# Value matmuls in fours, evenly placed attention steps, and closing steps inside the second wide layer

**Trace summary.** How to read it: one execution, slowest core, us unless ns; L and a number is a source line. 1 busy time by engine, 2 the same in 40 slices (tenths; PEclk the granted TensorE clock), 3 DMA queues, 4 the chain that set the end, 5 groups by cost and what they waited for, 6 DMA issues and landing times.

```text
span 3318.8 us, 45127 instructions; the slowest of 8 cores (3310.9 to 3318.8 us)
## 1 busy us (share of the span) xinstructions
PE 3163.9 (95%) x16199; PEld 1393.5 (42%) x16514; DVE 1102.2 (33%) x1592; ACT 1577.6 (48%) x1746; POOL 177.4 (5%) x226
## 2 busy tenths in 40 slices
PE   5999999999999999999999999999999999999998
PEld 2554544444444443433333443333333344444443
DVE  2476621333333214444444214455455421000001
ACT  2354434666665236666666136776776523000000
POOL 2332300000000000000000000000000000000000
PEclk8999999999999999999999999999999999999999
DMA  9343264444335543334334643344432344444443
GB/s 212 116 127 95 72 222 152 140 148 157 140 140 179 189 152 134 140 135 138 134 133 150 210 154 108 131 143 139 139 135 102 115 165 152 152 153 152 152 152 127
DMA packets 84517, 480.28 MB, mean 145 GB/s; under 512 B 8528, under 2 KB 16976, under 8 KB 36688
## 3 DMA queue, kind: packets, MB, share of 16 engines
q1 hardware_dynamic: 59376, 394.53, 35.3%
q0 software_dynamic: 24928, 82.84, 8.2%
HBM read 454.27 MB, written 29.36 MB: 146 GB/s over the span
## 4 chain that ended last, share of the span: by engine, by line
PE 80%; ACT 12%; issue 4%; DVE 2%; DMA 1%; DVEq 1%; another core or an unknown queue 0%; ACTq 0%; POOL 0%; POOLq 0%
PE pf L545 44%; PE psc L524 13%; ACT ptb L820 5%; ACT L820 4%; PE psc L380 4%; PE pav L398 4%; PE psc L567 3%; PE pf L567 3%; PE pf L474 2%; PE pf L489 2%; DMA wqk_bf<-wqk 1%; PE pk L489 1%; PE pf L482 1%; ACT abuf L876 1%; ACT bbuf L876 1%
## 5 line engine op out<-in xcount | busy, mean ns | idle before, releaser
L545 PE MATMUL pf<-bbuf,wring 128*128 128x512 bf16 x3988 | 899.7, 379 | 8.0 <-issue 3.5
L545 PE MATMUL pf<-abuf,wring 128*128 128x512 bf16 x3991 | 899.8, 379 | 7.9 <-issue 3.3
L644 DVE TENSOR_TENSOR sacc<-sacc,ptb 128x1024 f32<-128x1024 f32 (+3 forms) x576 | 604.9, 1050 | 506.5 <-ACT ptb L820 462.9
L820 ACT ACTIVATE ptb<-psc,mbp 128x1024 bf16<-128x1024 f32 (+3 forms) x640 | 594.5, 984 | 73.7 <-PE psc L380 50.3
L545 PEld LDWEIGHTS pf<-abuf,wring 128*128 128x128 bf16 x4096 | 389.2, 98 | 500.7 <-issue 49.9
L545 PEld LDWEIGHTS pf<-bbuf,wring 128*128 128x128 bf16 x4096 | 388.9, 98 | 499.7 <-issue 49.4
L876 ACT ACT_TABLE_LOAD x193 | 247.6, 1283 | 559.4 <-PE pf L545 559.4
L524 PE MATMUL psc<-xn_fm,wring 128*128 128x512 bf16 x2006 | 440.3, 379 | 6.4 <-DVE ytmp L701 3.1
L524 PEld LDWEIGHTS psc<-xn_fm,wring 128*128 128x128 bf16 x2048 | 200.0, 98 | 246.2 <-issue 5.7
L820 ACT ACT_TABLE_LOAD x198 | 254.0, 1283 | 8.9 <-PE psc L380 5.4
L380 PE MATMUL psc<-qb,kb 64*128 64x512 bf16 (+3 forms) x1280 | 195.7, 350 | 53.6 <-ACT ptb L820 53.6
(11 more groups left out here) (89 smaller groups left out, 1576.2 us busy)
## 6 DMA issues: line engine op xcount, KB each, us to landing
wring<-wall SPq DMA_DIRECT2D x352, 1024.0 KB, 5.3
xr<-x_kv SPq DMA_DIRECT2D x8, 2048.0 KB, 11.1
k_sp<-kst POOLq DMA_DIRECT2D x8, 1024.0 KB, 5.3
v_sp<-vst POOLq DMA_DIRECT2D x8, 1024.0 KB, 5.4
out<-xr POOLq DMA_DIRECT2D x8, 1024.0 KB, 6.2
kb<-k_sp POOLq DMA_DIRECT2D x8, 1024.0 KB, 8.3
vb<-v_sp POOLq DMA_DIRECT2D x8, 1024.0 KB, 7.8
xr<-x_kv POOLq DMA_DIRECT2D x3, 2048.0 KB, 15.0
```

Of the source, the lines that this page charges most:

```text
L545: ins = tensor.matmul(pf[oc % 2][:], wt[:, ic, :], src[:, ic, :], start=(ic == 0), stop=(ic == 31))
L644: vector.tensor_tensor(sacc[:, :, aw:512], sacc[:, :, aw:512], p_[:, :, aw:512], ALU.add).then_inc(s_sac, 1)
L820: scalar.activation(halves(ptb[:, (m - 1) % NP, :])[:, :, aw:512], halves(sc_buf(m)[:])[:, :, aw:512], AF.Exp, scale=0.125, bias=mbp[:, n: ...
```

**Starting point.**

| | before |
|---|---|
| median of 3 runs | 3323.63 us |
| profiled execution, its own time | 3320.55 us |
| its span, slowest core (core 4) | 3318.8 us |
| spans of the 8 cores | 3310.9 to 3318.8 us |
| granted TensorE clock, mean of a core | 0.991 to 0.995 of full speed |
| TensorE (PE) busy | 3163.9 us, 95% |
| ScalarE (ACT) busy | 1577.6 us, 48% |
| VectorE (DVE) busy | 1102.2 us, 33% |
| DMA | mean 145 GB/s |
| exponentials, L820 ACTIVATE | 640, mean 984 ns |
| gelu, L876 ACTIVATE | 256, mean 687 ns |
| ScalarE table loads at L820 and L876 | 198 and 193, mean 1283 ns |
| PE idle over 2000:2600 us (h1, h2 of block 2 with attention of group 3) | 34.1 us |
| PE idle over 2800:3200 us (block 3, no attention) | 1.9 us |

**Task.**

```python
x = x + attention(layernorm(x), Wqk, bqk, Wv, bv)      # causal, softmax(q k / 8) v
def ffn(x):                                            # x + ffn(layernorm(x))
    h = silu(x @ w1.T * w1_s) * (x @ w2.T * w2_s)      # 1024 -> 4096
    h = gelu(h @ h1.T * h1_s)                          # 4096 -> 4096
    h = gelu(h @ h2.T * h2_s)                          # 4096 -> 4096
    return h @ w3.T * w3_s                             # 4096 -> 1024
```

**Patch.** It changes five things. A step with c divisible by 4 does the value matmuls of the four chunks before it, the other steps none. The two places for steps in an output of h1 or h2 move from behind matmuls 15 and 31 to behind matmuls 7 and 23; ScalarE does the exponentials of both places ahead of the gelu. The closing steps of groups 1 and 2 count among the steps of h1 and h2 (67 and 99 in 128 places); those of group 3 (128 steps, no places left) run in w3 behind every second accumulator. In block b + 1, only the second pair of outputs of w1 and w2 waits for the emptied accumulators of w3. In the first stage the steps are weighted otherwise, and the statistics of the layer norm are taken in outputs 2 to 5, with its variance, root and shift two outputs earlier.

```diff
--- before.py
+++ after.py
@@ -182,14 +182,14 @@
 
     def steps_at(g, slot):
 
-        n = 4 * E_of(g)
+        n = 4 * E_of(g) + (3 if g + 1 < NGRP else 0)
         return (slot + 1) * n // 128 - slot * n // 128
 
     def first_steps(a, r):
 
         def done(s):
-            t = s // NT * 20 + min(s % NT, 8) + max(0, min(s % NT, 16) - 8) / 2 + max(0, s % NT - 16)
-            return int(68 * min(1.0, max(0.0, (t - 52) / (145 - 52))))
+            t = s // NT * 19 + min(s % NT, 8) * 1.125 + max(0, min(s % NT, 16) - 8) * 0.375 + max(0, s % NT - 16) * 0.875
+            return int(68 * min(1.0, max(0.0, (t - 50) / (141 - 50))))
         return done(NT * a + r + 1) - done(NT * a + r)
 
     own = lambda g: x_kv.rearrange("(t w p) d -> p t w d", w=2, p=128)[:, 4 * g:4 * g + 4, 0, :]
@@ -440,14 +440,15 @@
                         scores(g, hp, c + j)
                     if c == 2 and hp > 0:
                         denominators(n - 1)
-                    for j in range(k):
-                        if c >= 2:
-                            av(g, hp, c + j - 2)
-                        elif hp > 0:
-                            av(g, hp - 1, E + c + j - 2)
+                    if c % 4 == 0:
+                        for j in range(4):
+                            if c > 0:
+                                av(g, hp, c - 4 + j)
+                            elif hp > 0:
+                                av(g, hp - 1, E - 4 + j)
                     yield
-            av(g, 7, E - 2)
-            av(g, 7, E - 1)
+            for j in range(4):
+                av(g, 7, E - 4 + j)
             yield
             denominators(pair_n(g, 7))
             yield
@@ -517,7 +518,7 @@
                     tensor.wait_ge(s_w[u % 3], 16 * (u // 3 + 1))
                 if oc >= 2:
                     tensor.wait_ge(s_ev12, w - 1)
-                elif b >= 1:
+                elif b >= 1 and oc == 1:
                     tensor.wait_ge(s_yt, 8 * b)
                 for s_ in range(2):
                     for ic in range(8):
@@ -543,10 +544,10 @@
                         elif oc == 0:
                             tensor.wait_ge(s_evh, hgrp(b, 0, ic))
                         ins = tensor.matmul(pf[oc % 2][:], wt[:, ic, :], src[:, ic, :], start=(ic == 0), stop=(ic == 31))
-                        if ic == 15:
-                            attend(steps_at(b + 1, st * 64 + 2 * oc))
-                    ins.then_inc(s_mmh, 1)
-                    attend(steps_at(b + 1, st * 64 + 2 * oc + 1))
+                        if ic == 31:
+                            ins.then_inc(s_mmh, 1)
+                        if ic % 16 == 7:
+                            attend(steps_at(b + 1, st * 64 + 2 * oc + ic // 16))
             for u8 in range(8):
                 half, icg = u8 // 4, u8 % 4
                 u = b * NU + 80 + u8
@@ -567,7 +568,8 @@
                         ins = tensor.matmul(acc3[t], abuf[:, ic, t * 128:(t + 1) * 128], wt[:, j, :],
                                             start=(ic == 0), stop=(ic == 31))
                     ins.then_inc(s_mm3, 1)
-                attend(1)
+                    if t % 2 == 0:
+                        attend(1)
                 if u8 == 5 and b + 1 < NGRP:
                     for t in range(4):
                         if t >= 2:
@@ -724,19 +726,20 @@
         for a in range(NBLK):
             i = a + 1
             for r in range(NT):
-                if r == 0 and i < NBLK:
+                if r == 2 and i < NBLK:
                     vector.wait_ge(s_x, 16 * i)
-                if r < 8 and i < NBLK:
-                    ln_stat(i, x_of(i), r)
+                if 2 <= r < 6 and i < NBLK:
+                    ln_stat(i, x_of(i), 2 * r - 4)
+                    ln_stat(i, x_of(i), 2 * r - 3)
                 if r == 2 and a == 2:
                     bound_pairs(1, 0, 1)
                 if r == 8 and i == NBLK:
                     vector.drain()
                     for k in range(8):
                         ln_stat(i, x_of(i), k)
-                if r == 8:
+                if r == (6 if i < NBLK else 8):
                     ln_var(i)
-                if r == 9:
+                if r == (8 if i < NBLK else 10):
                     ln_nb(i)
                 if r >= 16:
                     t, half = (r - 16) // 2, r % 2
@@ -848,7 +851,7 @@
                     if r == 16:
                         scalar.wait_ge(s_tr, tr_n(a, 3))
                     ln_tile(i, x_of(i), xn_tm, r - 16)
-                if r == 9:
+                if r == (7 if i < NBLK else 9):
                     ln_sqrt(i)
                 if r == 18 and a == 1:
                     bound_roots(1, 0, 1)
@@ -868,14 +871,14 @@
                                   ).then_inc(s_ev12, 1)
             for st, (dst, scale) in enumerate(((bbuf, scc["sh1"]), (abuf, scc["sh2"]))):
                 for oc in range(32):
-                    for _ in range(steps_at(b + 1, st * 64 + 2 * oc)):
-                        next(more, None)
                     if oc == 0 and st == 0:
                         scalar.wait_ge(s_mul, (b + 1) * 32)
+                    for _ in range(steps_at(b + 1, st * 64 + 2 * oc) + steps_at(b + 1, st * 64 + 2 * oc + 1)):
+                        next(more, None)
                     scalar.wait_ge(s_mmh, hgrp(b, st, oc))
                     scalar.activation(dst[:, oc, :], pf[oc % 2][:], AF.Gelu, scale=scale[:, oc:oc + 1]).then_inc(s_evh, 1)
-                    for _ in range(steps_at(b + 1, st * 64 + 2 * oc + 1)):
-                        next(more, None)
+            for _ in more:
+                pass
             if b + 1 < NGRP:
                 ln_sqrt(NBLK + b + 1)
                 for t in range(4):
```

**Estimate beforehand.** The prediction took TensorE as the bound, busy 3163.9 of 3318.8 us. Stalls 69, shape turns 21 and closing steps with the next block's start 13 sum to 103 us less: 3222 us, range 3196 to 3258.

**Effect.** New time over old: 0.9673, so faster.

The changed kernel took 3215.54 us (median; 3212.89 the lowest), against 3323.63 us. The ratio is 0.9673, with a 95% interval of 0.9658 to 0.9689: 3.3% faster. The profiled execution took 3212.89 us; the slowest core in it has a span of 3211.1 us, 107.7 us less than before, and it is core 4, as before.

The account below looks back on a forecast made before the run.

Parts of the forecast that it names:

- The stalls: In h1 and h2 beside groups 3 and 2, the new places end scores' waits for exponentials: 95 x 0.73 = 69 us.
- The load of ScalarE: Per output beside group 3, exponentials, gelu and two table loads take 7.4 us, below TensorE's 9.3 us, so no stall.
- The shape turns: Half of 288 steps lose one turn of about 0.11 us, 16 us; in group 0, 48 of 64 do, 5 us.
- The closing steps: Leaving the last layer ends its accumulators' 10.2 us wait for VectorE, and 3 us at the next block's start: 13 us.
- The first stage: In the first stage, the new order of steps was counted as nothing.
- The rival: Value matmuls in fours wait 1.03 us in each of 144 blocks, 148 us: 3369 us; chance 0.02 for over 2% slower.

**Why the prediction was right, and where it was not.**

The forecast was 3222 us, 102 us less than before; the measured time is 3215.54 us, 108 less. The direction and nearly the size are right. The main cause of the outcome is that TensorE no longer waits for exponentials in h1 and h2, the two wide layers of 4096 outputs, and it comes from the order of ScalarE's queue. With nothing changed but ScalarE doing the exponentials of both steps ahead of an output's gelu, the kernel took 3252 us (ratio 0.9791), 69 us less: h1 and h2 lost 74, and w3, the last layer, took some 4 more. That the whole came within 7 us of the forecast is in part luck, as the closing steps gave some 12 us more than forecast and the new first stage cost some 8.

**The stalls.** The prediction put them at 95 outputs times 0.73 us, 69 us; 74 us were measured (46.8 us over 63 outputs beside group 3, 27.3 over 32 beside group 2, so 0.74 and 0.85 each). It named the right queue: exponentials behind a gelu and two table loads. The 99 waits of the profile, which it set beside the 95, are another count: 56 beside group 3, 40 beside group 2 and 3 in the first stage, as some outputs have two waits. It gave the wrong remedy, the new places: "With the steps behind matmuls 7 and 23, ScalarE has 16 matmuls between any two steps". There were 16 matmuls between any two steps beside group 3 before as well. What was short was ScalarE's path from the end of an output to the second exponential behind its gelu, 5.55 us (two loads, a gelu, two exponentials), against 4.7 us from one step to the next. The new order does the two exponentials of the last step at once, with their table in place, and the gelu, which nobody needs until the output after next, in the gap. The changed kernel with its steps put back behind matmuls 15 and 31 took 3211.8 to 3214.2 us, against 3212.9 to 3216.8: behind the new order, the places are worth nothing. What they would do under the old order was not run.

**The load of ScalarE.** The prediction summed ScalarE's work to 7.4 us per output beside group 3, below the 9.3 that TensorE needs. That holds: the output takes 9.19 us, and ScalarE is busy 79.77 of 100 us there.

**The shape turns.** With the value matmuls in fours, TensorE turns from one matmul shape to another less often. Forecast: 16 us in h1 and h2, for 144 turns of 0.11 us. Between the kernel before with ScalarE's order and the places changed (value matmuls in pairs) and the changed kernel with its closing steps put back in w3, which does fours, h1 and h2 beside groups 1, 2 and 3 lose 4.7, 1.6 and 8.5 us, 15 in all, which is 0.10 us a turn. Beside group 3 it is 8.5 / 64 = 0.13; beside group 2 it is 1.6 / 48 = 0.03, and there 15 of 47 steps with fours take 2.2 to 2.4 us between the wide matmuls around them, where those beside group 3 take at most 2.05, for a reason that stays open. The 0.11 itself was partly luck: it is 3.62 us less 16 matmuls at 0.219 us, and at the true pace of 0.2155 the same difference is 0.17, which would have forecast 25 us. The Trainium skill says in "TensorEngine Tiling (Array Packing)", Key Properties, that changing the tiling mode drains TensorE. The trace agrees in that a turn costs time, 0.13 us beside group 3. In the first stage, where the prediction saw 5 us, the kernel with the fours alone took 429.6 us against 432.6 (medians of the cores), 3 us less; kernels with the same first stage as before scattered by 1.2 us. The gain in h1 and h2 hangs on the order, though: with the fours alone the kernel took 3334 to 3335 us, some 13 more than before, as all value matmuls then ran behind TensorE's wait for ScalarE (0.99 us of them behind the scores, instead of 0.55), and none in the time of that wait. So the two parts do not add: alone, the fours lose; behind the new order, they gain.

**The closing steps.** Moving them out of w3 and waiting later at the next block's start was forecast at 13 us, all of it waits: 10 in w3 and 3 at the start. The 3 us went (3.1 us before, none after). The changed kernel with the closing steps put back in w3, which keeps the later wait, had a span 21.8 us longer, where the forecast has 10. The wait term was right (10.4 us); what was left out is that TensorE came out of these three waits of 3.3 to 3.6 us with its clock lowered, and lost 5.6 us more over the 16 matmuls behind each (in one of them they took 6.32 us at a granted clock of 0.54, where 3.46 is their time at 1.00). The Trainium skill, "TensorE: Matmul & The Clock Gate", Part 1, tells of two levels of the clock, 1.2 and 2.4 GHz, the lower one after the array has idled; a mean of 0.54 over these 6.32 us, between the two levels, agrees with most of them at the lower one. Of the other 5.8 us, 1.8 are waits for the last gelu, and the rest was not taken apart; the steps, once moved, changed h1 and h2 by +1.4 us beside group 1 and by -2.3 beside group 2. Nor was it VectorE's closing work alone that held the accumulators: in block 0 of the kernel before, VectorE waited 1.68 us for ScalarE's root of the layer norm just ahead of emptying them.

**The first stage.** "The first stage's new order of steps I count as nothing": this step failed. With the old weights and the old places of the layer norm's statistics, and all else of the change, the kernel took 3205.4 to 3206.5 us, against 3212.9 to 3216.8, some 8 us less. The new first stage costs 8.4 us there (437.8 against 429.4, medians of the cores), 6 to 8 us over all runs with fours. Its waits for the emptying of Q outputs are 5.8 us longer, those for exponentials 3.1 us shorter, so the waits by themselves account for a part only, and the cause of the rest stays open. The error on the closing steps, of about the same size, hid this one.

**The rival.** The strongest argument against the change was that the fours would make TensorE wait for the newest exponential and its mask in each of 144 blocks, 148 us. This did not come: the value matmuls' waits are 1.8 us in all, two of them, both in the first stage. By the code, in h1 and h2 the scores ahead of the value matmuls reuse the buffer of the newest chunk, so they have waited for its exponential already; only its mask was left to wait for.

**What to carry to other kernels.**

Where one engine serves two streams in one queue, read its path from the event that blocks the queue (here the end of an output) to the first result that the bottleneck waits for; putting the work whose result is needed late, the gelu, behind the work needed next gave more than any other part of this change, 69 us of 3321. Before bunching or moving work on the bottleneck, ask whether it now runs in the shadow of a wait, at a time when the engine would otherwise idle: it is free there, and the same edit that gains once the wait is gone loses while it is there. Judge a change of many parts by parts: one here was worth nothing, and one cost some 8 us.

**What the runs showed of the hardware.**

A wait of TensorE can cost more than its length. Beside group 3 of the kernel before, waits of up to 0.6 us left the granted clock at 1.00. But after 3.29 us idle, 16 matmuls of 512 columns took 4.81 us, at a granted clock of 0.71, and the next 16 took 3.46. After another such wait, of 3.28 us, they took 6.32 us at 0.54: the price varies by more than a microsecond for the same wait.

A table load of ScalarE cost its 1.28 us and nothing beside it. In the kernel with ScalarE's order changed alone, two exponentials start at 2144.61 and take 2.12 us, the load starts at 2146.75, and the gelu at 2148.05, 1.30 us on. The Trainium skill, "ScalarE: Activation LUTs", What ACT_TABLE_LOAD costs, gives about 1283 ns for the load, which agrees, and a drain of about 1380 ns with each switch, which does not show in this trace; here the measurement decides.

A few matmul records are missing in the trace of the kernel before, and so the pace of 0.219 us a matmul that the prediction took from 456 records in 100 us was too slow: the weight loads number 464 there, 0.2155 us each, and both traces agree on it. Counting weight loads is the safer reading.
